# A fused two-layer decoder on Trainium2: the quantised layers by column halves, and the time mix's weights loaded ahead of the keys

## The chip, the cores and the metric

The kernel runs on all 8 cores of one Trainium2 chip (two dies of four cores). Each core computes one of the 8 batch rows by itself; nothing is exchanged between cores. The time is device microseconds (us) of the slowest core. Each core has five engines that run in parallel and wait for each other by semaphores: TensorE (PE: matmuls, transposes), VectorE (DVE), ScalarE (ACT), GpSimd (POOL) and SyncE (SP), which issues all DMAs in one queue. TensorE writes to PSUM, 8 banks of 512 floats per partition.

## The reference

Per batch row x is 100 tokens by 512 channels, the context 722 by 384. Six stages are added to x in turn, each on a layer norm of x:

```
x = x + time_channel_mix(ln(x))       # k = xk@w_tk; v = xv@w_tv; r = sigmoid(xr@w_tr); a scan over tokens (wkv);
                                      # then a second norm and a 512->2048->512 MLP (w_ck, w_cv) with gate w_cr
x = x + attention16(ln(x), ctx)       # K = ctx@Wk+bk, V = ctx@Wv+bv, 16 heads of 32
x = x + experts(ln(x))                # top 2 of 8, all 8 computed: 64 weight blocks of 512x512
x = x + retention(ln(x))
x = x + attention16(ln(x), ctx)       # 16 heads of 64
x = x + quantised(ln(x)):
    h = x
    for blk in range(3):
        y = qlora(h, 2*blk)           # h @ dequant(q, scale).T + bias + (h @ la.T) @ lb.T
        y = gelu(layernorm(y, gamma[blk], beta[blk]))
        h = qlora(y, 2*blk + 1) + h
```

Everything is float32; in the kernel some products are split into high and low parts of a faster type (fp32r), others run as full float32, for which the trace shows two passes for one matmul of the program.

## The kernel before

One program, written out by hand for each engine in `build` (L1610 on): what is issued first on an engine runs first. Weights come in blocks of 128 partitions x 2048 floats (1 MB; the context's 768 KB) into a ring of 7 slots. `stream` (L62) lists the blocks in the order in which SP loads them and `places` (L75) says which earlier block's slot each one takes; a load past the seventh waits until that owner has been used.

**The first part.** SP issues x, the identity, the first half of the context (`ctx_load0`), `Wk`, the parameters, `w_tk`, `w_tv`, `w_tr`, the context's second half, `Wv` and the MLP's first two blocks (L1656 to L1666). `TimeMix.tensor` (L288) is PE's part: 7 warm-up matmuls on the identity (`keep_warm`), then `beside(0)`, one group of the keys of the first attention, then the transposes of the normed x, `beside(1)` with one more group, the products with `w_tk` and `w_tv`, `beside(2)` with two groups, and `w_tr`. A group (`KeysValues.tensor`, L802) is one bank: 128 channels of the keys by half the context (three matmuls, L822), or 128 rows of the values (three matmuls, L825). Of the keys there are 8 groups, of the values 6. `TimeMix.vector` (L335) normalises x twice, waits for the transposes (`tm_turn`) and the parameters, mixes neighbouring tokens (`tm_a`, semaphore `tm_mixed`, 4 counts for each of k, v, r), and, once the keys of the time mix are there (`tm_mm` 1), runs a long chain of scans that ends in `tm_ry`. PE then transposes back (`tensor_back`, L308), VectorE adds and normalises (`cm_norm`), and the channel mix follows (`ChannelMix.tensor`), whose first product is L260. ScalarE evacuates the groups between its exponentials (`beside_scans`).

**The last part.** `Quantised` runs six layers. Its weights are dequantised in place by POOL (`weight_pool`, one of them by VectorE, `weight`), and a low-rank product in banks 4 to 7 (`delta`) is added to them in four chunks (`add`, L1524, semaphore `f_sum`). For layer i PE transposes the 100x512 input into bank 3 (L238), ScalarE copies it (even layers, L1576) or takes the gelu of it in four chunks (odd layers, L1580), and four matmuls of 512 columns (L1562, 8 passes), one per chunk, accumulate on top of a bias product (L1542) in bank i % 3. After an even layer VectorE norms the result (`norm`: bn_stats, bn_aggr, POOL's power, then L220) and PE fills the wait with `delta` of the next layer, biases and 4 warm-up matmuls; after an odd layer VectorE adds the residual (L1603). The last result goes to x (L1607) and out by one DMA.

## Time and profile before

| | us |
|---|---|
| three runs | 489.8, 491.77, 492.01 (median 491.77) |
| the profiled execution | 486.92 |
| its span, slowest core (core 1) | 485.1 (cores 481.6 to 485.1) |
| PE busy | 458.2 (94%) |
| VectorE / ScalarE / GpSimd busy | 328.2 / 281.2 / 172.8 |

The profiled execution is one run; the span runs from its first to its last instruction on the slowest core, and 1.8 us of its time lie outside it. "L822" is a line of the kernel before. A row of the timeline gives the start, the time to the end of the last instruction of the row, the engine, the line, what is written and read, and in brackets how long the engine had been idle and what released it. Matmuls are pipelined and their ends are modelled, so the pace of PE is best read from one row's start to the next row's start. The granted clock was 0.995 or more of full speed on all cores.

### The profile page before, as it was taken

The page shows a single profiled execution, that of the slowest core. Times are in us where ns is not written, and L with a number is a line of the kernel's source. Part 1 is how long each engine was busy: PE and PEld are TensorE (multiplying, and loading weights), DVE is VectorE, ACT ScalarE, POOL GpSimd, SP SyncE. Part 2 cuts the span into 40 slices and gives each one's busy share as a digit, 9 for nine tenths or more (in the row PEclk, how much of TensorE's full clock was granted, in tenths as well). Part 3 has the DMA queues.
Part 4 walks back from the last instruction along what each step waited for, and adds up shares of the span by engine and source line. Part 5 has one row for each costly group of instructions (what it writes and reads, how often), then busy time and mean ns, then how long its engine had stood idle before and what let it go on. Part 6 is the DMA issues. An engine that isn't in the chain of part 4 may idle for free.

```text
span 485.1 us, 6876 instructions; the slowest of 8 cores (481.6 to 485.1 us)
## 1 busy us (share of the span) xinstructions
PE 458.2 (94%) x2667; PEld 320.7 (66%) x2667; DVE 328.2 (68%) x424; ACT 281.2 (58%) x368; POOL 172.8 (36%) x71
## 2 busy tenths in 40 slices
PE   2899999999999999999999999998999999999996
PEld 2684475566777777777777777768898786664332
DVE  3478784599469898999899989883022125645754
ACT  0271772678379888988898889843143216631111
POOL 1000000820004465656575757500004123840880
PEclk9999999999999999999999999999999999999999
DMA  7995497070099999999999999999375206626220
GB/s 191 333 324 210 140 303 251 1 259 4 3 328 332 328 325 342 348 351 335 353 327 331 334 351 346 344 336 250 66 251 183 86 1 200 230 75 196 84 89 18
DMA packets 19532, 111.08 MB, mean 229 GB/s; under 512 B 2312, under 2 KB 3336, under 8 KB 7724
## 3 DMA queue, kind: packets, MB, share of 16 engines
q1 hardware_dynamic: 19500, 110.63, 68.7%
q8 instruction: 22, 0.36, 0.3%
q14 instruction: 10, 0.08, 0.1%
HBM read 110.42 MB, written 0.20 MB: 228 GB/s over the span
## 4 chain that ended last, share of the span: by engine, by line
PE 75%; DVE 8%; DMA 7%; ACT 4%; issue 3%; POOL 3%; SPq 0%; POOLq 0%; DVEq 0%; ACTq 0%
PE ps L492 35%; PE ps L825 7%; DMA ring<-in_kv 5%; PE ps L251 5%; PE ps L822 4%; PE ps L936 4%; PE ps L963 4%; PE ps L950 3%; PE ps L260 3%; PE ps L238 3%; PE ps L1183 2%; DMA ring<-in_qw 2%; PE ps L1562 2%; POOL ring L1490 1%; POOL ring L1493 1%
## 5 line engine op out<-in xcount | busy, mean ns | idle before, releaser
L477 DVE TENSOR_TENSOR pairs<-ring,pairs 128x2048 fp32r<-128x2048 f32 x67 | 160.5, 2403 | 17.9 <-ACT pairs L469 16.9
L469 ACT ACTIVATE pairs<-ring 128x2048 fp32r<-128x2048 f32 x70 | 133.6, 1913 | 7.3 <-PE ps L492 7.0
L632 POOL TENSOR_TENSOR hp<-hg,hp 128x400 fp32r<-128x400 f32 x29 | 82.6, 2848 | 79.0 <-ACT hp L566 79.0
L492 PE MATMUL ps<-pairs,hp 128*100 128x512 f32 x432 | 107.4, 398 | 0.6 <-DVE hp L574 0.5
L492 PE MATMUL ps<-pairs,xp 128*100 128x512 f32 x396 | 97.2, 394 | 0.0
L492 PEld LDWEIGHTS ps<-pairs,hp 128*100 128x100 f32 x432 | 68.3, 165 | 26.0 <-DVE hp L574 1.9
L492 PEld LDWEIGHTS ps<-pairs,xp 128*100 128x100 f32 x396 | 64.9, 164 | 26.4 <-issue 0.5
L226 POOL TENSOR_TENSOR rstd<-mv,power 100x1 f32<-100x1 f32 x11 | 6.1, 554 | 187.9 <-DVE mv L218 187.9
L1077 DVE TENSOR_SCALAR_CACHE_REDUCE pr<-ps 100x724 f32<-100x724 f32 (+1 forms) x32 | 27.9, 909 | 13.7 <-PE ps L936 13.7
L1490 POOL TENSOR_SCALAR ring<-ring 128x2048 f32<-128x2048 int32 x5 | 26.9, 5370 | 18.4 <-DMA ring<-in_qw 18.1
L541 ACT ACTIVATE hs<-ps 100x512 f32<-100x512 f32 x36 | 21.5, 598 | 13.6 <-PE ps L492 13.4
L1493 POOL TENSOR_TENSOR ring<-ring 128x2048 f32<-128x2048 f32 x5 | 22.8, 4556 | 12.2 <-DMA ring<-in_scales 11.8
L936 PE MATMUL ps<-kt,qh 64*100 64x361 f32 (+2 forms) x128 | 23.4, 483 | 2.0 <-DVE pr L1077 1.3
L1562 PE MATMUL ps<-ring,xt 128*100 128x512 f32 x48 | 22.1, 602 | 3.4 <-ACT xt L1580 1.6
L1033 ACT ACTIVATE pr<-pr,nmax 100x722 f32<-100x722 f32 x16 | 14.3, 894 | 18.6 <-DVE pr L1077 18.6
L847 ACT ACTIVATE vv<-ps 128x512 f32<-128x512 f32 (+1 forms) x18 | 10.6, 592 | 24.5 <-PE ps L825 24.5
L1020 ACT ACTIVATE pt<-ps 128x500 f32<-128x500 f32 (+1 forms) x40 | 17.6, 482 | 7.8 <-PE ps L950 7.8
L963 PEld LDWEIGHTS ps<-pt,vv 128*32 128x32 f32 (+1 forms) x384 | 16.7, 123 | 7.9 <-ACT pt L1020 7.2
L251 PE MATMUL ps<-xt,ring 128*128 128x100 f32 x160 | 18.5, 276 | 3.5 <-ACT xt L1396 1.8
L822 PE MATMUL ps<-ctx_t,ring 128*128 128x362 f32 (+1 forms) x48 | 17.2, 512 | 4.8 <-DMA ring<-in_kv 4.8
L963 PE MATMUL ps<-pt,vv 128*32 128x100 f32 (+1 forms) x384 | 19.7, 251 | 1.5 <-ACT pt L1020 1.4
L251 PEld LDWEIGHTS ps<-xt,ring 128*128 128x128 f32 x160 | 18.1, 192 | 4.3 <-issue 2.2
(202 smaller groups left out, 669.2 us busy)
## 6 DMA issues: line engine op xcount, KB each, us to landing
ring<-in_w SPq DMA_DIRECT2D x85, 1024.0 KB, 11.3
ring<-in_qw SPq DMA_DIRECT2D x6, 1024.0 KB, 8.8
ring<-in_scales SPq DMA_DIRECT2D x24, 256.0 KB
ring<-in_kv SPq DMA_DIRECT2D x6, 768.0 KB, 13.5
lb<-in_lora_b SPq DMA_DIRECT2D x4, 384.0 KB, 14.9
ctx_t<-in_ctx SPq DMA_DIRECT2D x1, 543.0 KB, 7.7
ctx_t<-in_ctx SPq DMA_DIRECT2D x1, 540.0 KB, 17.4
bo_row<-in_bo SPq DMA_DIRECT2D x2, 200.0 KB
```

Of the source, the lines that this page charges most:

```text
L251: last = pe.matmul(m.ps[:, bank, c * S:(c + 1) * S], m.slot(b)[:, k, c * P:(c + 1) * P], src[:, k, :], start=k == 0, stop=k == KC - 1)
L469: ins = act.activation(self.pair(i)[:, 0, part], m.slot(self.raw[i])[:, part], ACT.Copy)
L477: eng.tensor_tensor(self.pair(i)[:, 1], m.slot(self.raw[i]), self.pair(i)[:, 0].bitcast(F32), ALU.subtract).then_inc(self.split(i)[0], 1)
L492: last = pe.matmul(self.m.ps[0:S, bank, :], src[:, a, k, :], w[:, b, k, :], start=start and k == 0 and a == b, stop=stop and k == KC - 1 a ...
L632: pool.tensor_tensor(self.hp[:, t % 2, 1], self.hg[:, t % 2], self.hp[:, t % 2, 0].bitcast(F32), ALU.subtract).then_inc(self.sem("h_low"), 1)
L822: last = pe.matmul(m.ps[:, bank, 0:part.stop - part.start], w[pw][:, k, c * P:(c + 1) * P], ctx[pc][:, k, part], start=first, stop=final)
L825: last = pe.matmul(m.ps[0:self.rows(j), bank, :], ctx[pc][:, k, j * P:j * P + self.rows(j)], w[pw][:, k, :], start=first, stop=final)
L936: last = pe.matmul(self.scores(j)[:, n, 0:part.stop - part.start], self.qh[rows, p, :], self.kv.kt[rows, c, part], start=True, stop=True)
L963: last = pe.matmul(m.ps[r:r + D, self.value_bank(p), c * S:(c + 1) * S], self.kv.vv[:, k, self.head(p, j), :], self.pt[:, j * KVC + k, :], ...
L1077: dve.tensor_scalar(to, self.scores(j), least, None, op, ALU.min, accum_out=self.nmax(p, j)).then_inc(self.sem("scores"), 1)
L1490: own(pool.tensor_scalar(q, q.bitcast(I32), 7.5, None, ALU.subtract))
L1562: last = pe.matmul(self.bank(i), m.xt[:, k, :], m.slot(self.q[i])[:, k, :], start=False, stop=k == KC - 1)
```

## The change

In the first part SP's list is reordered: the parameters, `w_tk` and `w_tv` come right behind x and the identity, then the context's first half and `Wk`, then `w_tr`. `stream` follows. On PE no group of keys stands before or between the transposes and the first two products of the time mix any more; 8 warm-up matmuls stand ahead of the transposes and 12 behind them. Two groups run ahead of `w_tr`, four ahead of `tensor_back`, two (6, 7) behind it, and two groups of the values (8, 9) behind the transposes of the channel mix. ScalarE evacuates the groups later to match.

In the quantised layers each result is computed by halves of 256 columns in two banks, so that eight matmuls of 256 columns take the place of four of 512; statistics, normalisation, transposes, copies and the residual add go by halves too, each with its own count; the transposes share the two banks of the next layer's result (banks 2*(i%2)+h); the biases are issued behind the transposes in even layers; the warm-up is 5 matmuls for 4; and x is stored by two DMAs. VectorE adds the first chunk of the next weights between the two halves of the normalisation.

```diff
-    blocks = [("kv", "Wk")] + [("w", n) for n in ("w_tk", "w_tv", "w_tr")] + [("kv", "Wv")]
+    blocks = [("w", n) for n in ("w_tk", "w_tv", "w_tr")] + [("kv", "Wk"), ("kv", "Wv")]
...
+def norm_halves(m, dve, own, halves, ready, eps):
+    m.norms += 1
+    for h, half in enumerate(halves):
+        dve.wait_ge(*ready(h))
+        own(dve.bn_stats(m.stat[:, h], half))
+    own.settle()
+    own(dve.bn_aggr(m.mv[:, :], m.stat[:, :, :].rearrange("s h n -> s (h n)")))
...
-        keep_warm(m, pe, 7, 7)
-        beside(0)
+        keep_warm(m, pe, 7, 8)
         pe.wait_ge(m.sem("tm_norm"), 1)
         to_channels(m, pe, m.xn, 3).then_inc(m.sem("tm_turn"), 1)
-        beside(1)
+        keep_warm(m, pe, 7, 12)
         for i, b in enumerate(self.blocks):
             if i == 2:
-                beside(2)
+                beside()
...
+            src = m.u if even and i > 0 else m.xn
+            for h in range(2):
+                pe.wait_ge(m.sem("f_h" if even else "f_norm"), 2 * (i // 2) + h + 1)
+                for k in range(h * KC // 2, (h + 1) * KC // 2):
+                    last = pe.transpose(self.turned(i, k), src[:, k * P:(k + 1) * P], m.ident[0:S, 0:S])
+                last.then_inc(m.sem("f_turn"), 1)
             if even:
-                pe.wait_ge(m.sem("f_h"), i // 2 + 1)
-                to_channels(m, pe, m.xn if i == 0 else m.u, self.T_BANK).then_inc(m.sem("f_turn"), 1)
-                pe.wait_ge(m.sem("f_xt"), i // 2 + 1)
...
+                biases(i)
             for k in range(KC):
...
-                last = pe.matmul(self.bank(i), m.xt[:, k, :], m.slot(self.q[i])[:, k, :], start=False, stop=k == KC - 1)
-            last.then_inc(m.sem("f_mm"), 1)
+                for h, cols in enumerate(self.COLS):
+                    last = pe.matmul(self.result(i, h), m.xt[:, k, :], m.slot(self.q[i])[:, k, cols], start=False, stop=k == KC - 1)
+                    if k == KC - 1:
+                        last.then_inc(m.sem("f_mm"), 1)
             if i + 1 < LAYERS:
                 self.delta(pe, i + 1)
             if even:
-                for b in range(i + 1, min(i + 3, LAYERS)):
-                    biases(b)
-                keep_warm(m, pe, self.T_BANK, 4)
+                keep_warm(m, pe, self.bank(i + 1, 0), 5)
+                biases(i + 1)
...
+        def applied(halves, done, add):
+            normed(m, dve, m.xn[:, first], halves[0]).then_inc(m.sem(done), 1)
+            self.add(dve, add, 0, 1)
+            normed(m, dve, m.xn[:, second], halves[1]).then_inc(m.sem(done), 1)
+            self.add(dve, add, 1, KC)
...
-                m.load_block(sp, AT["kv", "Wk"])
                 sp.dma_start(m.par[:, :], d["params"]).then_inc(m.sem("param_load"), 16)
                 m.load_block(sp, AT["w", "w_tk"])
                 m.load_block(sp, AT["w", "w_tv"])
+                sp.dma_start(m.ctx_t[:, :, KPARTS[0]], d["ctx"][:, :, KPARTS[0]]).then_inc(m.sem("ctx_load0"), 16)
+                m.load_block(sp, AT["kv", "Wk"])
...
-                tm.tensor(pe, lambda i: kv0.tensor(pe, *((0, 1), (1, 2), (2, 4))[i]))
-                kv0.tensor(pe, 4, 8)
+                tm.tensor(pe, lambda: kv0.tensor(pe, 0, 2))
+                kv0.tensor(pe, 2, 6)
                 tm.tensor_back(pe)
-                kv0.tensor(pe, 8, 9)
-                cmix.tensor(pe, lambda pe: kv0.tensor(pe, 9, 10))
+                kv0.tensor(pe, 6, 8)
+                cmix.tensor(pe, lambda pe: kv0.tensor(pe, 8, 10))
```

The start of PE's program before (`ident` the warm-up, `ctx_t,ring` the groups of keys, `tm_a,ring` the time mix):

```order
L232 MATMUL ps<-ident 128x128 [waits const_load]
L232 MATMUL ps<-ident 128x128 x6
L822 MATMUL ps<-ctx_t,ring 128x362 [waits block_load0,ctx_load0]
L822 MATMUL ps<-ctx_t,ring 128x362 x2
L238 MATMUL ps<-ident,xn 128x100 [waits tm_norm]
L238 MATMUL ps<-ident,xn 128x100 x3
L822 MATMUL ps<-ctx_t,ring 128x362 [waits block_load0,ctx_load0]
L822 MATMUL ps<-ctx_t,ring 128x362 x2
L251 MATMUL ps<-tm_a,ring 128x100 [waits block_load1,tm_mixed]
```

And after the change:

```order
L249 MATMUL ps<-ident 128x128 [waits const_load]
L249 MATMUL ps<-ident 128x128 x7
L255 MATMUL ps<-ident,xn 128x100 [waits tm_norm]
L255 MATMUL ps<-ident,xn 128x100 x3
L249 MATMUL ps<-ident 128x128 x12
L268 MATMUL ps<-tm_a,ring 128x100 [waits block_load0,tm_mixed]
L268 MATMUL ps<-tm_a,ring 128x100 x15
L268 MATMUL ps<-tm_a,ring 128x100 [waits block_load1,tm_mixed]
L268 MATMUL ps<-tm_a,ring 128x100 x15
L838 MATMUL ps<-ctx_t,ring 128x362 [waits block_load3,ctx_load0]
```

The two groups of keys that stood around the transposes now stand behind the second product of the time mix, and the transposes wait for the norm alone.

VectorE behind layer 0 of the quantised layers, before (`stat`, `mv` the statistics, `xn` the normed result, `ring<-ps,ring` the chunks of the next weights):

```order
L214 BN_STATS stat<-ps 100x6 [waits f_mm,dve_own]
L216 BN_AGGR mv<-stat 100x2 [waits dve_own]
L218 TENSOR_SCALAR mv<-mv 100x1 [waits dve_own]
L220 TENSOR_SCALAR xn<-ps,mv,rstd 100x512 [waits norm_rstd]
L1524 SCALAR_TENSOR_TENSOR ring<-ps,ring 128x512 [waits f_delta,f_weight]
L1524 SCALAR_TENSOR_TENSOR ring<-ps,ring 128x512 x3
```

And after the change:

```order
L228 BN_STATS stat<-ps 100x6 [waits f_mm,dve_own]
L228 BN_STATS stat<-ps 100x6 [waits f_mm]
L230 BN_AGGR mv<-stat 100x2 [waits dve_own]
L232 TENSOR_SCALAR mv<-mv 100x1 [waits dve_own]
L237 TENSOR_SCALAR xn<-ps,mv,rstd 100x256 [waits norm_rstd]
L1543 SCALAR_TENSOR_TENSOR ring<-ps,ring 128x512 [waits f_delta,f_weight]
L237 TENSOR_SCALAR xn<-ps,mv,rstd 100x256
L1543 SCALAR_TENSOR_TENSOR ring<-ps,ring 128x512 [waits f_delta,f_weight]
L1543 SCALAR_TENSOR_TENSOR ring<-ps,ring 128x512 x2
```

The statistics are two instructions, each with a wait of its own, and one chunk of the weights has moved between the halves of the normalisation.

PE from the end of layer 0 to layer 1 after the change (before, the same place holds `delta` x4, two bias products of 512 columns, 4 warm-up matmuls, 4 transposes under one wait, and 4 matmuls of 512 columns):

```order
L1551 MATMUL ps<-lb,la_t 128x512 [waits f_sum]
L1551 MATMUL ps<-lb,la_t 128x512 x3
L249 MATMUL ps<-ident 128x128 x5
L1570 MATMUL ps<-bias,own_layer 100x256 x2
L1582 MATMUL ps<-ident,xn 128x100 [waits f_norm]
L1582 MATMUL ps<-ident,xn 128x100
L1582 MATMUL ps<-ident,xn 128x100 [waits f_norm]
L1582 MATMUL ps<-ident,xn 128x100
L1593 MATMUL ps<-ring,xt 100x256 [waits f_sum,f_gelu]
L1593 MATMUL ps<-ring,xt 100x256
```

All four transposes still stand ahead of the layer's first matmul, the last two behind a wait for the second half.

## Rows read from the trace of the kernel before

**Rows 1.** The page: shares of the chain that ended last, by engine.

```profile
PE 75%; DVE 8%; DMA 7%; ACT 4%; issue 3%; POOL 3%; SPq 0%; POOLq 0%; DVEq 0%; ACTq 0%
```

**Rows 2.** Stretches: busy time by engine (instructions), granted clock, DMA share, GB/s.

```profile
12.37:16.11 3.74, 3.74 (x6) 2.05 (x7) 0.00 (x0) 0.00 (x0) 0.00 (x0) 1.00 0.98 337
85.00:100.00 15.00, 14.23 (x78) 7.89 (x76) 8.90 (x24) 10.01 (x13) 13.52 (x3) 1.00 0.02 5
150.00:300.00 150.00, 150.00 (x716) 108.69 (x715) 139.14 (x85) 133.11 (x128) 92.29 (x38) 1.00 0.99 338
```

**Rows 3.** Timeline of PE, first part: start, us, engine, line, operation, [idle before <-releaser].

```profile
4.21 3.35 PE L232 MATMUL ps<-ident 128*128 128x128 f32 x14 [4.21 <-DMA ident<-in_ident]
12.37 3.90 PE L822 MATMUL ps<-ctx_t,ring 128*128 128x362 f32 x6 [4.81 <-DMA ring<-in_kv]
...
19.71 7.39 PE L251 MATMUL ps<-tm_a,ring 128*128 128x100 f32 x64 [1.24 <-DVE tm_a L274]
26.94 3.84 PE L822 MATMUL ps<-ctx_t,ring 128*128 128x362 f32 x12
30.61 3.71 PE L251 MATMUL ps<-tm_a,ring 128*128 128x100 f32 x32
34.16 7.45 PE L822 MATMUL ps<-ctx_t,ring 128*128 128x360 f32 x24
41.93 0.64 PE L308 MATMUL ps<-ident,tm_a 128*100 128x128 f32 x4 [0.32 <-DVE tm_a L411]
...
45.70 0.56 PE L238 MATMUL ps<-ident,xn 100*128 100x100 f32 x4 [0.55 <-DVE xn L220]
...
49.27 7.11 PE L260 MATMUL ps<-ring,tm_a 128*100 128x512 f32 x16 [0.41 <-DVE tm_a L274]
...
78.01 5.31 PE L825 MATMUL ps<-ring,ctx_t 128*128 128x512 f32 x12
```

**Rows 4.** Timeline of VectorE, first part.

```profile
8.19 0.55 DVE L220 TENSOR_SCALAR xn<-u,mv,rstd 100x512 f32<-100x512 f32 x1 [0.67 <-POOL rstd L226]
16.74 1.25 DVE L349 TENSOR_SCALAR tm_h<-ps,par 128x100 f32<-128x100 f32 x4 [8.00 <-PE ps L238]
...
23.56 0.57 DVE L357 COPY tm_k<-ps 128x400 f32<-128x400 f32 x1 [2.04 <-PE ps L251]
```

**Rows 5.** The chain of waits, 0 to 13 us, and the DMA of the context's second half.

```profile
2.32 9.91 DMA ring<-in_kv
...
ctx_t<-in_ctx SPq DMA_DIRECT2D x1, 540.0 KB, 17.4
```

**Rows 6.** Timeline of PE, quantised layers 0 to 2.

```profile
443.42 3.68 PE L1562 MATMUL ps<-ring,xt 128*100 128x512 f32 x8 [0.59 <-DVE ring L1524]
447.03 1.14 PE L1532 MATMUL ps<-lb,la_t 32*128 32x512 f32 x8
448.10 0.70 PE L1542 MATMUL ps<-bias,own_layer 38*100 38x512 f32 x2
448.72 1.16 PE L232 MATMUL ps<-ident 128*128 128x128 f32 x8
449.84 0.56 PE L238 MATMUL ps<-ident,xn 100*128 100x100 f32 x4
450.93 3.68 PE L1562 MATMUL ps<-ring,xt 128*100 128x512 f32 x8 [0.53 <-ACT xt L1580]
...
456.77 3.68 PE L1562 MATMUL ps<-ring,xt 128*100 128x512 f32 x8 [0.59 <-ACT xt L1576]
```

**Rows 7.** Timeline of VectorE, quantised layers: statistics, normalisation, last result.

```profile
447.20 0.70 DVE L214 BATCH_NORM_STATS2 stat<-ps 100x6 f32<-100x512 f32 x1 [2.27 <-PE ps L1562]
...
448.97 0.81 DVE L220 TENSOR_SCALAR xn<-ps,mv,rstd 100x512 f32<-100x512 f32 x1 [0.66 <-POOL rstd L226]
...
481.42 0.69 DVE L1607 SCALAR_TENSOR_TENSOR x<-ps,x 100x512 f32<-100x512 f32 x1 [1.94 <-PE ps L1562]
```

**Rows 8.** A group by line and shape: busy us, mean ns of one.

```profile
L1107 DVE TENSOR_TENSOR ot<-ps,qh 128x300 f32<-128x300 f32 x2 | 0.9, 466 | 0.7 <-ACT qh L1039 0.7
```

More of the change, by code:

```diff
@@ L219, in norm, with normed @@
     dve.wait_ge(m.sem("norm_rstd"), m.norms)
+    return dve.tensor_scalar(dst, src, m.mv[:, 0:1], m.rstd[:, 0:1], ALU.subtract, ALU.mult)
+def norm_halves(m, dve, own, halves, ready, eps):
[5 more added lines that the diff above has]
+    own(dve.bn_aggr(m.mv[:, :], m.stat[:, :, :].rearrange("s h n -> s (h n)")))
+    own.settle()
+    dve.tensor_scalar(m.mv[:, 1:2], m.mv[:, 1:2], eps, None, ALU.add).then_inc(m.sem("norm_var"), 1)
+    dve.wait_ge(m.sem("norm_rstd"), m.norms)
+def normed(m, dve, dst, src):
     return dve.tensor_scalar(dst, src, m.mv[:, 0:1], m.rstd[:, 0:1], ALU.subtract, ALU.mult)
@@ L1521, in add @@
         dve.wait_ge(m.sem("f_delta"), i + 1)
-        for k in range(KC):
+        for k in range(lo, hi):
             w = m.slot(self.q[i])[:, k]
@@ L1541, in biases @@
         def biases(i):
-            pe.matmul(self.bank(i), self.own_layer[:, i, :], self.bias, start=True, stop=False)
+            for h, cols in enumerate(self.COLS):
+                pe.matmul(self.result(i, h), self.own_layer[:, i, :], self.bias[:, cols], start=True, stop=False)
         self.delta(pe, 0)
@@ L1573, in scalar, with ready @@
         for i in range(LAYERS):
-            act.wait_ge(m.sem("f_turn"), i + 1)
-            if i % 2 == 0:
-                act.activation(m.xt[:, :, :], turned(m, self.T_BANK), ACT.Copy).then_inc(m.sem("f_xt"), 1)
-            else:
-                for k in range(KC):
+            for h in range(2):
+                act.wait_ge(m.sem("f_turn"), 2 * i + h + 1)
+                part = slice(h * KC // 2, (h + 1) * KC // 2)
+                if i % 2 == 0:
+                    of = m.ps[:, self.bank(i + 1, h), 0:KC // 2 * S].rearrange("p (k s) -> p k s", s=S)
+                    act.activation(m.xt[:, part, :], of, ACT.Copy).then_inc(m.sem("f_xt"), 1)
+                    continue
+                for k in range(part.start, part.stop):
                     g = (i // 2) * KC + k
-                    act.activation(m.xt[:, k, :], m.ps[:, self.T_BANK, k * S:(k + 1) * S], ACT.Gelu, scale=m.col("gamma", g),
-                                   bias=m.col("beta", g)).then_inc(m.sem("f_gelu"), 1)
+                    act.activation(m.xt[:, k, :], self.turned(i, k), ACT.Gelu, scale=m.col("gamma", g), bias=m.col("beta", g)
+                                   ).then_inc(m.sem("f_gelu"), 1)
     def vector(self, dve, own):
         m = self.m
-        norm(m, dve, own, m.x[:, :], m.xn[:, :]).then_inc(m.sem("f_h"), 1)
-        self.add(dve, 0)
-        dve.wait_ge(m.sem("f_h"), 1)
+        first, second = self.COLS
+        def ready(i):
+            return lambda h: (m.sem("f_mm"), 2 * i + h + 1)
+        def applied(halves, done, add):
[3 more added lines that the diff above has]
+            self.add(dve, add, 1, KC)
+        own.settle()
+        halves = [m.x[:, cols] for cols in self.COLS]
+        norm_halves(m, dve, own, halves, lambda h: (m.sem("f_factor"), 2), EPS)
+        applied(halves, "f_h", 0)
+        dve.wait_ge(m.sem("f_h"), 2)
         own(dve.tensor_copy(m.u[:, :], m.xn[:, :]))
@@ L1591, in vector @@
         for i in range(LAYERS):
-            bank = self.bank(i)
-            dve.wait_ge(m.sem("f_mm"), i + 1)
+            halves = [self.result(i, h) for h in range(2)]
             if i % 2 == 0:
-                norm(m, dve, own, bank, m.xn[:, :], EPS * self.HALF ** 2).then_inc(m.sem("f_norm"), 1)
-                self.add(dve, i + 1)
+                norm_halves(m, dve, own, halves, ready(i), EPS * self.HALF ** 2)
+                applied(halves, "f_norm", i + 1)
                 if i == 0:
@@ L1601, in vector @@
                     own.settle()
-            elif i < LAYERS - 1:
-                dve.scalar_tensor_tensor(m.u[:, :], bank, 1 / self.HALF, m.u[:, :], ALU.mult, ALU.add).then_inc(m.sem("f_h"), 1)
+                continue
+            to, done = (m.u, "f_h") if i < LAYERS - 1 else (m.x, "f_out")
+            for h, cols in enumerate(self.COLS):
+                dve.wait_ge(*ready(i)(h))
+                dve.scalar_tensor_tensor(to[:, cols], halves[h], 1 / self.HALF, to[:, cols], ALU.mult, ALU.add).then_inc(m.sem(done), 1)
+            if i < LAYERS - 1:
                 self.add(dve, i + 1)
-                dve.wait_ge(m.sem("f_h"), i // 2 + 2)
-            else:
-                dve.scalar_tensor_tensor(m.x[:, :], bank, 1 / self.HALF, m.x[:, :], ALU.mult, ALU.add).then_inc(m.sem("f_out"), 1)
+                dve.wait_ge(m.sem("f_h"), i + 3)
 def build(nc, d):
```

44 lines of the change are left out of this document (23 added, 21 removed).

## The prediction

> **What bounds the kernel now.** I read the page first, then the busy time by stretches, then the timelines of PE and VectorE at the two ends of the program, where the change is. The chain that ended last is three quarters PE [rows 1]. In the middle there is nothing to win or lose by this change: from 150 to 300 us PE is busy for 150.00 of 150 us, with the DMA engines at 0.99 [rows 2]. Between the first part and that stretch the DMA engines rest (0.02 from 85 to 100 us, [rows 2]), because the ring is full and each further load waits for an owner to be used. So whatever the first part gains moves the later loads along with PE, and should reach the end whole.
>
> The first part is different. PE stands still from the end of the warm-up (7.56) to 12.37, released by the DMA of `Wk` [rows 3], which lands 9.91 us after its issue [rows 5]; VectorE has had its normed x since 8.74 (8.19 + 0.55) and then idles 8.00 us, because the transposes stand behind a group of keys on PE [rows 4]. That group runs at half pace: 6 passes take 3.90 us, while 12 such passes later take 3.67 (26.94 to 30.61) [rows 3]. The profile says that the throttle granted all of the clock there [rows 2]; the pace is that of the lower of TensorE's two levels (1.2 GHz), after 4.8 us of idleness, and the first 14 warm-up passes ran at it too (3.35 us for 14, 0.24 each, against 0.14 for the 8 at 448.72 [rows 3, 6]). From 16.1 on PE is nearly full. VectorE's chain of scans starts at 23.56 and releases PE at 41.93.
>
> **First part, step by step.** The transposes no longer wait for `Wk`. They start at about 8.8. VectorE's first mix was ready 2.97 us after its row at 16.74 (PE at 19.71), and that row stood about 0.55 behind the transposes' start, so the first four counts of `tm_mixed` come at 8.8 + 0.55 + 2.97 = 12.3. The parameters are third in the queue, with 373 KB in all, and are no bound. `w_tk` has 1397 KB up to its end, where before 1575 KB (x 200, identity 64, context 543, `Wk` 768) had landed at 12.24; from there to the landing of the context's second half at 6.5 + 17.4 = 23.9 [rows 5] some 3721 KB came in 11.7 us, 319 KB per us. So `w_tk` lands by 12.24 - 178/319 = 11.7, `w_tv` by 14.9, `Wk` by 19.0, `w_tr` by 22.2.
>
> The 24 new warm-up passes stand between the transposes and the product. At 0.14 each they end at 9.3 + 3.4 = 12.7; at 0.24 each, 15.1. PE is busy from 4.21 with a gap of 0.8 us only, and before, the pace doubled after 3.7 us of passes (12.37 to 16.11). I take a few slow passes and start the product with `w_tk` at t = 13.0 (bounds 12.4 and 15.1).
>
> From t on PE has the same work in another order, at the paces of [rows 3], start to start: two products of the time mix 7.23 (19.71 to 26.94), two groups of keys 3.67, `w_tr` 3.55 (30.61 to 34.16), four groups 7.4, the turn back 0.5, two groups 3.7, the turn for the channel mix 0.4, two groups of values 5.15 (their row of 12 passes lasts 5.31). That is 31.6. Two waits could stretch it. The turn back waits for VectorE's chain, which took 18.37 us (23.56 to 41.93) from the end of the first product: t + 3.6 + 18.4 = t + 22.0, and PE comes there at t + 21.85, so 0.15 is lost. From there the norm took 3.77 (41.93 to 45.70), while PE works 0.5 + 3.7 = 4.2: no wait, and VectorE's next mix (3 us) lies under 5.15 us of values. The weights are in time: `Wk` is wanted at t + 7.2 = 20.2 against 19.0, `w_tr` at 23.9 against 22.2. ScalarE now evacuates the first two groups between the logarithm and the second exponential as before. So L260 starts at 13.0 + 31.75 = 44.75, where it started at 49.27: **-4.5 us** (bounds -5.1 and, at the slow pace, -2.4). What goes is the half pace (1.9), the waits of 1.24, 0.32, 0.55 and 0.41, together 4.4; what is late next is PE itself.
>
> **Quantised layers, step by step.** Everything is set against [rows 6, 7]; T is the end of a layer's matmuls on PE.
>
> Matmuls: 8 passes take 3.61 us start to start, 0.427 each and 0.19 for the first load. Now 16 passes stream the same columns in total. At 362 columns a pass is 0.306 (3.67/12) where half the 512's pace gives 0.302, so a pass has little that is fixed. Bounds for 256 columns: 0.213 (half of 0.427) and 0.306 (it can't be slower than 362 columns). I take 0.223, near the first, since both rows lie on one line: 16 x 0.223 + 0.19 = 3.76, +0.15 a layer, **+0.9**. The Trainium skill ("TensorE: Matmul & The Clock Gate", the section on 56 ns against 53.3 ns) puts the fixed cost of a matmul at about 2.5 ns at the full clock; by it 8 more passes cost 0.02 a layer, and the sum would be 0.8 lower. No row here has 256 columns.
>
> Behind an even layer (3 times), before: T to the next first matmul is 3.90 (447.03 to 450.93). Now the first half is done 2 passes earlier, so its statistics (a 512-column one takes 0.70; two VectorE instructions, 0.69 at 512 [rows 7] and 0.466 at 300 columns [rows 8], put 256 at 0.42) lie under the last passes, and the second's end at T + 0.60 instead of 0.87: normalising starts at T + 1.65 instead of 1.94. The first half is normed at T + 2.15, but PE is in `delta`, 10 warm-up passes and biases until 1.07 + 1.4 + 0.3 = T + 2.8. The second half comes behind one chunk of weights (0.62): 1.65 + 0.42 + 0.62 + 0.5 = T + 3.2, its two transposes end at 3.6, and the first matmul, which stands behind all four, starts at T + 3.65, ScalarE's first gelu being done by then. **-0.2** each, -0.6; the weights' chunk gives back most of what the halves win.
>
> Behind an odd layer (2 times), before: 2.23 (456.77 less 450.93 + 3.61). `delta` holds PE to T + 1.07 as before, so the residual by halves wins nothing. Then four transposes (0.5) run with the copy of the first half beside them and 0.3 of biases, and the first chunk of weights (from T + 1.27, 0.65 long) sets the start at T + 1.95: **-0.3** each, -0.6.
>
> Layer 0: statistics on two halves of x cost +0.1 and the second half waits for a chunk, but the biases and copies lie beside: **+0.1**. End: the last add handles 256 columns behind the last pass, 0.42 for 0.69, the first half's store is issued before: **-0.3**. Sum of this part: 0.9 - 0.6 - 0.6 + 0.1 - 0.3 = **-0.5**; its own bounds are -1.4 (passes at 0.213) and +7.5 (passes at 0.306).
>
> Together -5.0 on the profiled execution's 486.92, which gives 481.9. That execution lies 4.85 below the median of the runs shown (491.77), so the same gain there gives 486.8; with the clock's share rounded against me (the few slow passes may be more) I state **487.0**.
>
> **Rivals.**
> 1. *The clock stays low through the new warm-up.* For: the first 14 passes all ran at 0.24, and the new ones follow a pause. By the skill's "HAM clock gate" part of the same page the low clock is the default and activity releases it, at a point that varies from run to run; no second run here shows that. Then t = 15.1 and the first product starts slow as well (some 0.5 more): the first part gives 1.9 instead of 4.5, time 489.4.
> 2. *The passes cost nothing more* (0.213, no fixed part): 486.0. For it the two paces 0.427 and 0.306; against, the shorter the pass, the more a load of 100 columns shows.
> 3. *A weight comes late.* `w_tk` after 15 or `Wk` after 22 (margins of 0.6 to 1.7 us), since DMAs issued later share the engines; or PE waits for ScalarE's evacuations in the channel mix. Half the first part's gain goes: 489.3.
> 4. *The halves cost more than everything wins.* Twice the weight loads on PE: if a load of 100 columns can't hide under 256 columns, a pass takes up to 0.306 and six layers cost +8.5 instead of +0.9: 494.6. It decides from 0.275 a pass on (5.0 us over 96 passes are 0.052). Against it: 32 passes of 100 columns, each with a load, take 3.6 (30.61 to 34.16), 0.11 a pass, so a load is at most that long [rows 3].
>
> **How the numbers follow.** Forecast 0.62, own range 485.3 to 488.6; rival 1 0.14; rival 2 0.10; rival 3 0.10; rival 4 0.04. The range 484.0 to 490.2 takes in rivals 1 to 3 and the spread of the runs before, and leaves rival 4 out. A measurement of this kernel tells about 0.5% (2.5 us) from no change. Faster by more than that: all of the forecast and rival 2 (less 0.02 for noise), and about a third of rivals 1 and 3 (0.08): 0.78. Slower by more: 0.04. Within: 0.18.
>
> **What would show it.** Right: the PE row with `w_tk` at 12.4 to 13.5 without a DMA named as its releaser; warm-up rows with passes of 0.14 behind the transposes; L260's row (L277 in the changed kernel) at 44.5 to 45.3; the 16 passes of a quantised layer in 3.65 to 3.85; 3.6 to 3.8 from T behind even layers, 1.9 to 2.0 behind odd ones; the experts' stretch as full as before. Wrong: 24 passes in over 4.5 us; PE idle with a DMA as releaser ahead of 25 us; PE idle between 45 and 85 us that was not there before; passes of over 0.25.

## The result and the profile after

The changed kernel takes 486.69 us (median of 20 executions, 485.4 to 490.83), the kernel before 490.80 beside it: ratio 0.9924, 95% interval 0.9907 to 0.9941, so 2.9 to 4.6 us less. The prediction said 487.0 in 484.0 to 490.2, and faster. The number holds; several of the terms behind it do not, and two of them cancel.

The profiled execution after took 489.82, one of the longest of the twenty, where the one before took 486.92. Its slowest core is core 7 with 488.0; the other seven need 479.5 to 483.2. The profile page shows core 7, so its chain [PE 74%, DVE 8%, DMA 7%, against rows 1] can't be set against before's core 1. I compare core 1 of both (span 485.1, then 482.7), and all eight where a number scatters.

The timeline of PE, core 1 after, first part (start, us, engine, line, operation, idle before and its releaser), which answers to [rows 3]:

```profile
4.59 3.78 PE L249 MATMUL ps<-ident 128*128 128x128 f32 x16 [4.59 <-DMA ident<-in_ident]
9.17 0.56 PE L255 MATMUL ps<-ident,xn 100*128 100x100 f32 x4 [0.80 <-DVE xn L220]
9.57 2.87 PE L249 MATMUL ps<-ident 128*128 128x128 f32 x24
12.82 7.39 PE L268 MATMUL ps<-tm_a,ring 128*128 128x100 f32 x64 [0.39 <-DVE tm_a L291]
20.05 3.84 PE L838 MATMUL ps<-ctx_t,ring 128*128 128x362 f32 x12
...
35.04 0.65 PE L324 MATMUL ps<-ident,tm_a 128*100 128x128 f32 x4 [0.30 <-DVE tm_a L427]
...
39.50 5.34 PE L841 MATMUL ps<-ring,ctx_t 128*128 128x512 f32 x12
44.68 3.60 PE L277 MATMUL ps<-ring,tm_a 128*100 128x512 f32 x8
```

No row names a DMA behind the identity's. The first keys start at 20.05 with their weights there. The 24 new passes take 0.12 each where the first 16 take 0.24. The channel mix (L277) starts at 44.68, where L260 started at 49.27. In all cores its start moved from 47.20 to 49.37 (mean 48.55) to 44.20 to 46.35 (mean 44.80).

The gain of core 1, followed along its marks in the two PE timelines:

| mark in core 1 | before | after | gain |
|---|---|---|---|
| channel mix | 49.27 | 44.68 | 4.59 |
| experts' norm turned | 133.93 | 129.25 | 4.68 |
| retention's norm turned | 330.62 | 327.36 | 3.26 |
| retention's products start | 334.44 | 331.49 | 2.95 |
| first `delta` of the quantised layers | 439.05 | 437.71 | 1.34 |
| last quantised matmul has ended | 481.25 | 479.63 | 1.62 |
| span | 485.1 | 482.7 | 2.4 |

So the first part's gain reached the experts whole and 3.3 us of it was gone by the first `delta`. What was lost in the experts (1.4) goes with the stream of weights. ScalarE shows it: inside the experts it waited for the DMA of a weight 4 times in core 1 after (2.95 us in all) and 25 times in the eight cores together, where before it did so once; most in cores 2 and 3, which lost most there (3.2 and 3.4 us). The busy time by stretches, of before's core 1, first the experts' last part, then the retention's products (us; PE, PEld, DVE, ACT, POOL busy; granted clock, DMA share, GB/s):

```profile
300.00:330.62 30.62, 30.12 (x146) 22.26 (x145) 25.29 (x22) 19.50 (x21) 10.11 (x5) 1.00 1.00 341
334.44:338.00 3.56, 3.56 (x32) 3.56 (x32) 0.00 (x0) 0.32 (x1) 0.00 (x0) 1.00 1.13 192
```

And after, core 1:

```profile
300.00:327.36 27.36, 25.97 (x124) 19.07 (x123) 21.69 (x19) 15.53 (x16) 6.03 (x3) 1.00 0.98 336
331.49:335.00 3.51, 3.51 (x23) 3.51 (x24) 0.00 (x0) 0.32 (x1) 0.00 (x0) 0.72 1.07 179
```

From 150 to 300 us the cores after got 334 to 338 GB/s at a DMA share of 1.00, those before 338 to 340. PE stands 1.39 us ahead of the retention instead of 0.50. Then the granted clock falls: 0.72 over the first 3.5 us of the retention's products, 1.00 before. Timeline of ScalarE, core 1 after:

```profile
326.96 1.49 ACT L801 ACTIVATE kv_high<-ring 128x1536 fp32r<-128x1536 f32 x1 [6.18 <-DMA ring<-in_kv]
328.46 1.28 ACT L1409 ACT_TABLE_LOAD   x1
...
330.93 0.52 ACT L1412 ACTIVATE xt<-ps 128x400 f32<-128x400 f32 x1
```

PE had turned the norm at 327.36, but the copy of it (`xt`) stands on ScalarE behind the split of the last weights (`kv_high`), which waits for their DMA; a table load (1.28), `theta` and three evacuations of keys stand between the split and the copy. PE runs 9 leftover key passes, until 329.39, and then has nothing for 2.10 us. From the turn to the products passed 2.30 to 3.82 us before (mean 3.15) and 2.54 to 4.66 after (mean 3.88); in cores 0, 1, 4 and 7 after, the products then took 9.02 us where all others took 7.39. That is the lower of the two levels (1.2 GHz) for a while, 1.63 us a time.

Core 7 met three late events: its 24 new warm-up passes took 4.45 (product at 14.60), it had the slow products, and a third that the profiled execution before shows only in small. Timelines of VectorE, POOL and PE, core 7 after, spread attention's last product:

```profile
428.75 3.81 DVE L1123 TENSOR_TENSOR ot<-ot,qh 128x400 f32<-128x400 f32 x1 [1.39 <-ACT qh L1055]
427.61 4.53 POOL L1512 TENSOR_TENSOR ring<-ring 128x2048 f32<-128x2048 f32 x1
432.71 7.06 PE L1199 MATMUL ps<-ring,ot 128*100 128x512 f32 x12 [2.13 <-DVE ot L1123]
```

VectorE's product ends 0.42 after POOL's product of weights (428.75 + 3.81 = 432.56; 427.61 + 4.53 = 432.14). Alone it takes 0.57. PE waits 2.13 for it and then runs its 12 passes in 7.06 instead of 5.32. In core 1 before, POOL's product ended at 425.21 + 4.55 = 429.76 and VectorE's product, of 1.30 us, at 430.19: the same collision, grazed. It took at most 1.81 in any core before, and PE waited at most 0.12 for it.

The quantised layers after, timeline of PE, core 1, which answers to [rows 6]:

```profile
437.71 1.14 PE L1551 MATMUL ps<-lb,la_t 32*128 32x512 f32 x8
438.79 1.83 PE L249 MATMUL ps<-ident 128*128 128x128 f32 x14
440.94 0.39 PE L1582 MATMUL ps<-ident,xn 100*128 100x100 f32 x2 [0.33 <-DVE xn L237]
441.86 0.39 PE L1582 MATMUL ps<-ident,xn 100*128 100x100 f32 x2 [0.53 <-DVE xn L237]
442.18 0.47 PE L1570 MATMUL ps<-bias,own_layer 38*100 38x256 f32 x2
442.58 3.70 PE L1593 MATMUL ps<-ring,xt 128*100 128x256 f32 x16
446.21 1.14 PE L1551 MATMUL ps<-lb,la_t 32*128 32x512 f32 x8
...
449.91 3.70 PE L1593 MATMUL ps<-ring,xt 128*100 128x256 f32 x16
453.54 1.14 PE L1551 MATMUL ps<-lb,la_t 32*128 32x512 f32 x8
454.61 0.56 PE L1582 MATMUL ps<-ident,u 100*128 100x100 f32 x4
455.10 0.48 PE L1570 MATMUL ps<-bias,own_layer 38*100 38x256 f32 x2
455.66 3.67 PE L1593 MATMUL ps<-ring,xt 128*100 128x256 f32 x16
```

The timeline of VectorE there and at the end, which answers to [rows 7]:

```profile
440.47 0.41 DVE L237 TENSOR_SCALAR xn<-x,mv,rstd 100x256 f32<-100x256 f32 x1 [0.68 <-POOL rstd L243]
440.80 0.68 DVE L1543 SCALAR_TENSOR_TENSOR ring<-ps,ring 128x512 f32<-128x512 f32 x1
441.40 0.40 DVE L237 TENSOR_SCALAR xn<-x,mv,rstd 100x256 f32<-100x256 f32 x1
...
445.96 0.80 DVE L228 BATCH_NORM_STATS2 stat<-ps 100x6 f32<-100x256 f32 x2 [2.03 <-PE ps L1593]
...
454.82 2.48 DVE L1543 SCALAR_TENSOR_TENSOR ring<-ps,ring 128x512 f32<-128x512 f32 x4 [0.48 <-PE ps L1551]
...
479.37 0.79 DVE L1653 SCALAR_TENSOR_TENSOR x<-ps,x 100x256 f32<-100x256 f32 x2 [1.45 <-PE ps L1593]
```

From the first `delta` to the end of the span: 46.1 before, 45.0 after in core 1 (46.0 to 46.1 and 44.8 to 45.1 in all). Times below are medians of the timed executions, ratios with 95% intervals; "mean core" is the mean span of all cores over those executions, "slowest core" the mean of each one's longest span. Disturbed executions, in which a die's clock fell, are left out of both.

### The profile page after: what moved, and what is told of

Read it like the earlier page. It is cut to its first block, busy times and chain, and to the rows that moved or that the text cites. A ratio compares the mean times of both kernels' runs of the same rounds, so it can differ in the third digit from the quotient of the medians.

```text
span 488.0 us, 7068 instructions; the slowest of 8 cores (479.5 to 488.0 us)
## 1 busy us (share of the span) xinstructions
PE 466.3 (96%) x2753; PEld 336.8 (69%) x2753; DVE 332.1 (68%) x435; ACT 281.8 (58%) x371; POOL 172.7 (35%) x71
## 4 chain that ended last, share of the span: by engine, by line
PE 74%; DVE 8%; DMA 7%; ACT 5%; issue 3%; POOL 3%; POOLq 0%; DVEq 0%; ACTq 0%
PE ps L508 31%; PE ps L841 8%; PE ps L268 5%; PE ps L838 4%; PE ps L952 4%; PE ps L979 4%; DMA ring<-in_w 4%; DMA ring<-in_kv 3%; PE ps L966 3%; PE ps L277 3%; PE ps L1593 3%; PE ps L1199 3%; PE ps L255 2%; ACT pairs L485 1%; PE ps L249 1%
## 5 line engine op out<-in xcount | busy, mean ns | idle before, releaser
L268 PE MATMUL ps<-xt,ring 128*128 128x100 f32 x160 | 20.2, 291 | 3.6 <-ACT xt L1412 1.9
L249 PE MATMUL ps<-ident 128*128 128x128 f32 x118 | 18.3, 319 | 5.0 <-DMA ident<-in_ident 5.0
L249 PEld LDWEIGHTS ps<-ident 128*128 128x128 f32 x118 | 17.2, 230 | 8.5 <-DMA ident<-in_ident 5.0
L268 PEld LDWEIGHTS ps<-xt,ring 128*128 128x128 f32 x160 | 19.7, 206 | 4.5 <-issue 2.2
L1593 PE MATMUL ps<-ring,xt 128*100 128x256 f32 x96 | 22.1, 383 | 0.2
```

The costliest lines, as they stand in the source:

```text
L249: pe.matmul(m.ps[:, bank, 0:P], m.ident[:, :], m.ident[:, :], start=True, stop=True)
L268: last = pe.matmul(m.ps[:, bank, c * S:(c + 1) * S], m.slot(b)[:, k, c * P:(c + 1) * P], src[:, k, :], start=k == 0, stop=k == KC - 1)
L1593: last = pe.matmul(self.result(i, h), m.xt[:, k, :], m.slot(self.q[i])[:, k, cols], start=False, stop=k == KC - 1)
```

## The experiments

The theory I took to the chip: the first part gives 4 us and more, the quantised layers about 1; what is missing is lost at the retention (ScalarE's order, then half pace) and at VectorE's collision with POOL. The rival: half of the first part's gain can't arrive, because the stream of weights bounds the middle once PE comes earlier.

**Each part alone, and the whole again.** e1 has the first part of the change, with the quantised layers as before; e2 the reverse, and this is its edit against the changed kernel:

```diff
-    blocks = [("w", n) for n in ("w_tk", "w_tv", "w_tr")] + [("kv", "Wk"), ("kv", "Wv")]
+    blocks = [("kv", "Wk")] + [("w", n) for n in ("w_tk", "w_tv", "w_tr")] + [("kv", "Wv")]
...
+                tm.tensor(pe, lambda i: kv0.tensor(pe, *((0, 1), (1, 2), (2, 4))[i]))
+                kv0.tensor(pe, 4, 8)
```

e3 is the changed kernel, unedited.

> The changed order of the first part alone, quantised layers as before. Theory A (the first part wins 4.6 us up to the channel mix, the stream of expert weights takes 1.4 to 2.6 of it back ahead of the retention, since PE gets there before the weights do): 2 to 3.5 us faster than before, and the products of the retention start only 2 to 3 us earlier although the channel mix starts 4.6 earlier. Theory B (the first part's gain is kept whole and the column halves lose something): 4.5 us faster than before, and faster than the full change.

> The quantised layers by halves alone, first part as before. By the two traces the layers' first product comes 0.5 us later, the waits behind even layers are 0.2 shorter each, those behind odd ones 0.1, the 16 passes cost no more than the 8, and the end wins 0.5 to 0.8. Theory A: 0.5 to 1 us faster than before, within what can be told from none. Theory B: slower than before by 0.5 to 1.5 us.

> The changed kernel once more, beside the others on the same chip. Both theories: 3.5 to 4.5 us faster than before. It is the base of the next one, and its trace says whether the wait ahead of the retention's products (0.5 to 2.7 us by core) and the half pace of these products in some cores are there again.

| run | ratio to before (488.69) | mean core | slowest core |
|---|---|---|---|
| before | | 484.14 | 486.69 |
| e1 | 0.9908 [0.9879, 0.9938] | 480.30 | 482.38 |
| e2 | 0.9999 [0.9972, 1.0027] | 483.60 | 486.95 |
| e3 | 0.9891 [0.9864, 0.9919] | 479.55 | 481.58 |

Mean core: 3.8 from the first part, 0.5 from the quantised layers, 4.6 together; the parts add up. In e1 the retention's products start 3.8 us earlier in the mean core (333.15 to 329.38) and the kernel gains 4.6, so theory A of its expectation missed, and the gain is kept. That the quantised layers win anything, the time of e2 can't tell: its interval is 1.3 us to either side. Its trace can: from the first `delta` on the cores take 44.8 to 45.1, the same 1.1 less as in the changed kernel. But its VectorE product took 3.78 in core 6, and 2.47 and 2.06 in two more: the collision doesn't need the new first part. In e3 the retention's products took 7.39 in every core, though the wait ahead of them was 2.04 to 4.59, the experts took 196.7 us in core 1 as before, and the kernel won 5.3 us, more than the 3.5 to 4.5 expected. So the half pace and the slower stream of the first profile are not fixed parts of the change. They come and go, and not in one profile alone: the mean granted clock was 0.996 or less in 102 of the 152 cores of the first measurement's 19 executions, and in 3 of the 48 of e3; the kernel before was slower beside the first as well (490.80 for 488.69). The rival's claim of a bound by the stream falls where the stream runs as before: in e3 the cores had 338 to 340 GB/s, ScalarE waited for a weight once in all eight, and the whole gain arrived at the retention's turn (330.00 to 326.34 in the mean core).

**The copy ahead of the split.** e4, the changed kernel with ScalarE's `xt` copy issued before it waits for the last weights:

```diff
     def scalar(self, act, between, behind):
...
         act.activation(m.xt[:, :, :], turned(m, 3), ACT.Copy).then_inc(m.sem("ret_xt"), 1)
+        behind()
...
-                kv1.high(act, 1)
-                ret.scalar(act, lambda i: kv1.scalar(act, CUTS[i], CUTS[i + 1]))
+                ret.scalar(act, lambda i: kv1.scalar(act, CUTS[i], CUTS[i + 1]), lambda: kv1.high(act, 1))
```

> The changed kernel, with ScalarE's split of the second key weight of the second attention behind the copy of the retention's transposed input and no longer ahead of it; nothing is left out. Theory A: the copy no longer stands behind a transfer that lands at 326 to 328 us, so PE's wait for it falls to under 0.8 us, no core runs these products at half pace, and the kernel gains 1.5 to 3 us over the changed one. A rival (PE waits there for something that comes as late by itself, as the key groups or the split's own users): under 0.5 us, and the wait shows up behind, at the groups of keys that need the split.

Ratio 0.9853 [0.9824, 0.9881]; mean core 477.83, slowest 479.68. Timelines of ScalarE and PE, core 1 of e4:

```profile
327.48 0.50 ACT L1412 ACTIVATE xt<-ps 128x400 f32<-128x400 f32 x1
327.86 1.49 ACT L801 ACTIVATE kv_high<-ring 128x1536 fp32r<-128x1536 f32 x1
...
328.76 7.28 PE L268 MATMUL ps<-xt,ring 128*128 128x100 f32 x64
```

The copy no longer waits for anything but the turn, PE goes from the leftover keys into the products without a pause, and from turn to products it is 1.85 to 1.87 in every core, with 7.28 for the products. The mean wait of e3 was 3.35; 1.5 of the 1.7 us per core between e3 and e4 is that. The table load has gone from this place as well: it now runs at 320.35, while ScalarE has nothing else to do.

**The same edit on the kernel before** (e11).

> The kernel before the change, with the copy ahead alone. In its trace this wait took 2.3 to 3.8 us by core (mean 3.15). If it falls to 1.9 as in e4, the cores win 1.3 us in the mean and the kernel 1 to 2 us: then e4's gain over the changed kernel is for the most part one that stood open before the change. If under 0.5 us, the change itself made that wait the one that counts.

Ratio 0.9942 [0.9919, 0.9965]; mean core 482.47 for 484.44, slowest 483.71 for 486.54. The queue on ScalarE was a fault of the kernel before as well, worth 2.0 us a core there; of these the shorter wait explains 1.3 (3.15 to 1.87), and the rest is not traced. The change did not make the fault: the edit gives 2.0 before, 1.7 on the changed kernel (e3 to e4) and 2.0 where the stream is loaded further (e9 to e10, below).

**POOL held back, and POOL put on top of VectorE.** Both have e4's edit. In e5 POOL's product of layer 2's weights waits until VectorE's `ot` is done, in e6 it is released so as to meet it:

```diff
-    ffn.weight_pool(pool, own, i)
+    ffn.weight_pool(pool, own, i, (m.sem("b_ot"), 1) if i == 2 else None)          # e5
+    ffn.weight_pool(pool, own, i, (m.sem("b_spread_mm"), 1) if i == 2 else None)   # e6
```

> The kernel with the copy ahead (e4), and POOL's multiplication of the third layer's weights held until VectorE has scaled the first half of the second attention's heads. Theory C (VectorE's product of two SBUF tiles waits while POOL's tensor_tensor runs; past 1.7 us this reaches PE): the product takes 0.57 us in every core, PE never waits for it, and the slowest core wins 0.3 to 1 us over e4. Rival (its length has another cause, as semaphore or PSUM traffic): lengths of 0.6 to 2.5 us by core as before, no gain.

> The same multiplication of POOL held until PE has spread the sums, about 0.8 us ahead of VectorE's product, so that the two meet in every core. Theory C: the product takes 3.5 to 4.5 us in every core, PE waits 1.9 to 2.8 us for it ahead of the output weights' products, and some cores run these at half pace; 2 to 4 us slower than e5. Rival: no more than 0.5 us.

e5: ratio 0.9844 [0.9809, 0.9880] to a before of 488.00, mean core 477.84, slowest 479.05. e6: 0.9937 [0.9913, 0.9962], 481.72 and 483.31. Timelines of POOL, VectorE and PE, core 1 of e6:

```profile
423.29 4.52 POOL L1515 TENSOR_TENSOR ring<-ring 128x2048 f32<-128x2048 f32 x1 [3.81 <-PE ps L1000]
423.68 4.56 DVE L1123 TENSOR_TENSOR ot<-ot,qh 128x400 f32<-128x400 f32 x1 [1.39 <-ACT qh L1055]
428.39 7.06 PE L1199 MATMUL ps<-ring,ot 128*100 128x512 f32 x12 [2.88 <-DVE ot L1123]
```

And of VectorE, POOL and PE, core 1 of e5:

```profile
422.10 0.58 DVE L1123 TENSOR_TENSOR ot<-ot,qh 128x400 f32<-128x400 f32 x1 [1.39 <-ACT qh L1055]
422.85 4.52 POOL L1515 TENSOR_TENSOR ring<-ring 128x2048 f32<-128x2048 f32 x1 [4.19 <-DVE ot L1123]
423.76 5.32 PE L1199 MATMUL ps<-ring,ot 128*100 128x512 f32 x12
```

0.57 to 0.58 in all eight cores of e5, 4.55 to 4.56 in all of e6. In e6 VectorE's product again ends 0.43 after POOL's (428.24 and 427.81). The full collision costs 2.88 of waiting and, in six of the eight cores, 1.74 of half pace: 4.6 in those cores, 3.9 us in the mean core between e5 and e6. By the Trainium skill ("SBUF — State Buffer", the section on who interferes with whom) a VectorE instruction with two SBUF inputs contends with a GpSimd one that reads SBUF, since its second input comes through an interface that both share; by that rule, the trace agrees. In the mean core e5 is no better than e4 (477.84, 477.83), since the product takes 0.57 to 2.51 there and PE waits at most 0.83 for it; its worth is in the slowest core (479.05 for 479.68), and that this difference is real isn't shown.

**Layer 0 as before.** e7 has e4's edit, and layer 0's statistics and norm in one piece, its biases ahead of the transposes:

```diff
+            if i == 0:
+                biases(0)
...
-        norm_halves(m, dve, own, halves, lambda h: (m.sem("f_factor"), 2), EPS)
-        applied(halves, "f_h", 0)
+        norm(m, dve, own, m.x[:, :], m.xn[:, :]).then_inc(m.sem("f_h"), 2)
+        self.add(dve, 0)
```

> The kernel with the copy ahead (e4), with quantised layer 0 as before the change: one set of statistics, x normed in one piece, biases ahead of the transposes; results still by halves. By the trace the halves cost this layer 0.5 us (first product 4.87 against 4.37 behind the factors' product). If that stands: first product back at 4.3 to 4.4, 0.5 us faster than e4. Rival (the biases and the shared banks are what costs): 4.7 or more.

Ratio 0.9837 [0.9804, 0.9870]; mean core 477.27, 0.6 under e4 and e5. Timeline of PE, core 1 of e7:

```profile
433.67 1.14 PE L1552 MATMUL ps<-lb,la_t 32*128 32x512 f32 x8
434.74 1.83 PE L249 MATMUL ps<-ident 128*128 128x128 f32 x14
436.50 0.48 PE L1571 MATMUL ps<-bias,own_layer 38*100 38x256 f32 x2
437.02 0.56 PE L1585 MATMUL ps<-ident,xn 100*128 100x100 f32 x4
437.84 3.70 PE L1596 MATMUL ps<-ring,xt 128*100 128x256 f32 x16 [0.26 <-ACT xt L1613]
```

From `delta` to the first product 4.17 us, against 4.87 in the changed kernel (442.58 less 437.71) and 4.37 before. The biases stand where PE waits anyway, and the second half no longer waits for a chunk of weights.

**Without the 24 new warm-up passes.** e8 has e4's edit and drops one line:

```diff
-        keep_warm(m, pe, 7, 12)
```

> The kernel with the copy ahead (e4), without the 12 warm-up matmuls behind the transposes. Theory D (they buy a full clock for the time mix's products, and cost 1.5 us only in cores where the clock rises late): the product with w_tk starts at 12.3 to 13.0 in every core, but after 3 us of idleness PE falls to or stays at half pace for it in most cores; the channel mix starts 1 to 3 us later. Rival (the clock has risen with the first eight and stays): the cores with the late clock start 1.5 us earlier and the slowest core wins 1 us.

Ratio 0.9895 [0.9861, 0.9929]; mean core 480.03, 2.2 over e4. Timeline of PE, core 1 of e8:

```profile
8.75 0.93 PE L255 MATMUL ps<-ident,xn 100*128 100x100 f32 x4 [0.81 <-DVE xn L220]
12.77 9.48 PE L268 MATMUL ps<-tm_a,ring 128*128 128x100 f32 x64 [3.09 <-DVE tm_a L291]
```

The product starts no earlier here (12.77), so passes of 0.12 lie wholly under VectorE's mix; it runs its first part at half pace, 9.48 for 7.39 (9.4 to 10.6 in the cores). In three cores of e4 the passes themselves are slow and hold the product back, so in the mean core it starts 0.5 earlier without them (12.60 for 13.08) and takes 2.6 longer. The passes are worth the difference, 2.2 us: of e1's 3.8 some 1.6 would be left without them, an estimate from these two.

**The stream loaded further.** To see what a stream that lags would do, e9 is the changed kernel with 1 MB more to load among the experts, in four pieces of 256 KB that nothing uses; e10 adds e4's edit to it.

```diff
+        if b in EXTRA:
+            sp.wait_ge(self.sem("extra"), 16 * EXTRA.index(b))
+            sp.dma_start(self.extra[:, :], d["w"][d["w_at"][what]][:, 0:KC * C // 4]).then_inc(self.sem("extra"), 16)
```

> The changed kernel with 1 MB more to load: four pieces of 256 KB go to a tile that nothing reads, between blocks of the experts' weights; nothing is left out. Theory A (at the end of the experts PE has used up its lead over the stream of weights, which runs at the full share of the DMA engines; ScalarE's wait for the second key weight then holds the retention): 1 MB is 3.1 us at 340 GB/s, so the split's weight lands 3 us later, PE's wait from the retention's transposes to its products grows from 2.0 to 4.6 us to 5 to 7.6, in most cores the products run at half pace (9 us for 7.4), and the kernel is 3 to 5 us slower than the changed one. Rival (the stream has room): under 0.5 us.

> The same 1 MB more, in the kernel with the copy ahead (e4). Theory A: the copy is free of the transfer, so the wait stays at 1.9 us and the products at full pace; what is left is a wait at the groups of keys that need the split, and in the experts if the stream is late there already: 0 to 2.5 us slower than e4. Rival: as slow as e9.

e9: 1.0104 [1.0066, 1.0142] to a before of 488.39, mean core 486.66, slowest 491.35. e10: 1.0058 [1.0031, 1.0085], 484.66 and 489.61. Both are dearer than expected: e9 lies about 10 us over the changed kernel's time, 7 in the mean core, and e10 about 10 over e4. The busy time by stretches, core 2 and then core 3 of e9:

```profile
150.00:300.00 150.00, 150.00 (x717) 108.70 (x716) 138.01 (x84) 131.86 (x127) 93.63 (x38) 1.00 1.00 344
200.00:250.00 50.00, 50.00 (x239) 36.14 (x238) 46.66 (x28) 44.43 (x43) 32.82 (x14) 1.00 0.99 362
...
150.00:300.00 150.00, 143.51 (x675) 101.95 (x674) 129.25 (x80) 123.82 (x120) 85.95 (x36) 1.00 0.99 318
200.00:250.00 50.00, 45.12 (x214) 32.02 (x213) 40.09 (x25) 38.41 (x38) 27.85 (x12) 1.00 0.99 296
```

One core is fed at 344 GB/s and stays full, its neighbour at 318 and stands for 6.5 us inside the experts. The retention's turn comes at 328.0 in the first and 337.6 in the second. So 1 MB (3 us at 340 GB/s) doesn't cost each core 3 us; the rates part, and the slowest core sets the time. They part between neighbours: cores 0 and 1, 2 and 3, 4 and 5, 6 and 7 have 662 to 664 GB/s together in each pair (663 to 665 in e10), though single cores have 318 to 344. And the sum is lower than e3's 677 to 679: in the 50 us in which most of the added pieces load the mean core has 325 GB/s for 342 in e3, and from 250 to 300 us all have 333 to 344 again. So the pieces cost more than their bytes, the retention's turn coming 6.6 us later in the mean core than in e3 (332.97 for 326.34), for a reason that no run separates. The edit of e4 takes away the half pace (three cores of e9 have 9.02; e10 has 7.28 in all) and 2 us, but nothing of the stalls ahead of it. What these two show is how close the middle is to the stream: the kernel has room for less than this load. Whether the late cores of the first profile were at the same edge is likely from their 334 to 338 GB/s and ScalarE's 25 waits for weights, but wasn't separated from other causes.

**All three edits together.** e12: the changed kernel with the copy ahead (e4), POOL held (e5) and layer 0 whole (e7).

> The changed kernel with all three: the copy ahead, POOL's multiplication held, layer 0 normed in one piece with its biases ahead. The three touch different places: 479.5 to 480.3, 7.7 to 8.5 us faster than before; mean core 477.1 to 477.4.

479.96 us, ratio 0.9825 [0.9797, 0.9853] to a before of 488.39, mean core 477.12, slowest 478.26: 8.4 us faster than the kernel before, and ahead of the changed one, whose ratio was 0.9891 at best (e3). All three signs are in its trace: turn to products 1.85 to 1.87, `ot` 0.57 to 0.58, `delta` to first product 4.17 to 4.18. What still parts its cores goes with the clock at the start: four ran the 24 new passes in 4.19 to 4.74 and span 477.3 to 478.6, the other four ran them in 2.87 and span 476.1 to 476.6.

## Why the prediction was right, and where it was not

Right, by its own steps:
- The product with `w_tk` at 12.4 to 13.5: 12.82, released by VectorE's mix, no DMA. The weights came in time.
- The channel mix at 44.75: 44.68. The gain of 4.5 us was 4.59 in core 1, but 3.75 in the mean of the cores (48.55 to 44.80), as core 1 before was one of the late ones: a term read from one core was 0.8 too large for the mean one.
- The gap behind an even layer: 3.70 (446.21 to 449.91) for the 3.65 predicted and 3.90 before.

Missed or mis-sized:
- *"Should reach the end whole."* This failed where the first profile was taken: of 4.68 us at the experts 1.34 was left at the first `delta`. The argument was that the later loads move along with PE. They do up to the experts; in these the stream has a share of 0.99 to 1.00 and no lead, and the first engine that waits for it is ScalarE, with the copy that PE needs queued behind. [rows 2] showed the share of 0.99, and I read it only as busy, not as a bound with nothing to spare. Of the 3.34 us lost in core 1, 1.42 went inside the experts, 0.31 between the turn and the products, and 1.61 behind the products' start, where they took 9.02 for 7.39. e4 shows that the order on ScalarE makes the wait at the copy, and the half pace is gone with it; the 1.42 it would not give back, as e10's stalls stay, and why the stream was slower in that measurement stays open.
- *Rival 1, the clock.* It had a chance of 0.14 as a case of its own; it came half true in two cores of eight: their 24 passes took 4.43 and 4.45 (2.87 in the others, 5.8 at the slow pace), and the product started 5.0 behind the transposes' start for 3.65, 1.3 to 1.4 us late, but itself ran at the full clock (7.29). In the nine other traces with these passes it is three to five cores of eight. It was no alternative for a run, but one for a core, and the slowest of eight sets the time.
- *A collision I didn't have at all:* VectorE's product with POOL's, up to 3.81 us and the half pace behind it. It decided the slowest core of the first profile.
- *16 passes +0.15 a layer.* Measured +0.02: 3.63 start to start (449.91 to 453.54) for 3.61, 0.227 a pass with the first load in it, 0.215 without (3.63 less 0.19, over 16). The term was 0.9 for six layers and is 0.1: rival 2. By the Trainium skill ("TensorE: Matmul & The Clock Gate", the section on 56 ns against 53.3 ns) a matmul has some 2.5 ns of its own at the full clock, from which 0.02 a layer is an estimate; by that rule, the trace agrees, and I should have followed it.
- *Layer 0, +0.1.* Measured +0.5 (4.87 for 4.37): the norm's second half waits for a chunk of 0.68 and its transposes for it (441.86), and the biases, 0.40 start to start, now stand behind them. I wrote that the biases lie beside other work; in the row they stand on the path. e7 gets 0.7 back.
- *Odd layers, start at T + 1.95.* Measured T + 2.12 (453.54 to 455.66) for 2.23 before: `delta` 1.07, transposes 0.49, and 0.56 from the biases' start to the product. The weights' chunk starts at T + 1.28 (454.82, where I had 1.27), and one takes 0.68 (440.80), so it ends at about T + 1.96, and the two biases, 0.40 by layer 0's, end at T + 1.96 too: chunk and PE are level, and which of them holds the last 0.16 is not shown.
- *The end, -0.3.* Measured -0.8: from the last matmul's end to the end of the span 3.07 for 3.85. VectorE's two adds (0.79 together) begin at 479.37, ahead of the last matmul's end at 479.63, and the wait behind the last store's issue is shorter too, about 1.7 for 2.3.

The quantised part in all: predicted -0.5, measured -1.1. e3, where no core of the trace had the slow products, won 5.3 in time and 4.6 in the mean core; the first measurement won 4.1 for the forecast's 5.0, and its low clocks fit that, but the difference is not taken apart. That the stated 487.0 sits 0.3 us from the median is partly luck. The kernel before took 490.80 beside it, 0.97 less than the 491.77 that I started from, and the gain was 4.1, 0.7 less than the stated number takes off: the two cancel in part. Inside the gain two more do: the second part gave more, and the first didn't arrive whole. One bound was added up wrongly, without harm: rival 4's six layers at 0.306 a pass come to +8.9, not +8.5.

## What to carry to other kernels

With eight cores and the slowest of them as the time, ask of each gain not only whether it arrives in the core of the profile, but which waits have hardly any lead and scatter among the cores. On an engine that works in the order of its program, put nothing that another engine waits for behind a wait for a DMA: moving one copy ahead of such a wait was worth 2.0 us to the kernel before and 1.7 to the changed one. Where a forecast is read from one core, look first where that core stands among the eight. A pause of PE is paid twice where the clock falls behind it.
